# Edge gathers with two step buffers, and totals by cell turned on VectorE, in a graph network kernel

### Which function is being tuned?

```python
# layer 0: every edge has weights from a small MLP of its 8 radials
h = silu(silu(edge_attr_8 @ W1 + b1) @ W2 + b2) @ W3 + b3
m = product(x[src], edge_attr_4, h)              # 32 channels an edge
x = layernorm(x + x + self_product(x) + segment_sum(m, dst) / 4)   # shortened
# three convolutions: 64 taps, 8 of them nonzero for an edge
z   = einsum('nc,kco->nko', x, W)
msg = sum over 8 corners of basis[:, s] * z[src, wi[:, s]]
agg = segment_sum(msg, dst) / max(count, 1)
x   = batchnorm(leaky(agg + x @ R + b) + x)      # no leaky in the last one
# then a layernorm of the sum of the stage's input and its result
```

### Which lines change?

`xg` and `idx` get a second buffer each, by the parity of the step. The indices of a step come in one load, asked for when the gathers of two steps earlier (the same buffer) have landed. A group of gathers of step i waits for VectorE's use of that group in step i - 2. The loops of GpSimd, VectorE and SyncE get bodies of two steps. To make room, `row_hot` and `picked` move into the shared tile `big`.

The totals are turned by VectorE's 32x32 transposes. In layer 0 TensorE no longer takes part: VectorE turns the scan's result in SBUF, degrees go out with a small ScalarE copy and a second store. In a convolution one matmul with `fold` adds the four partition groups into PSUM, and VectorE turns that behind chunk 4 of the step two later. ScalarE only stores, in rows of 2 KB where it stored 128 bytes a piece, behind chunk 5 instead of chunk 3.

```diff
-        idx = sb("idx", [P, STEP], I32)
+        idx = sb("idx", [P, 2, STEP], I32)
-        xg = sb("xg", [P, STEP, CH])
+        xg = sb("xg", [P, 2, STEP, CH])
-        rts = sb("rts", [P, 8 * CELL0])
+        rts = sb("rts", [2 * CH, ROW0])
...
-            def load_indices(i, before):
-                for half in range(2):
-                    for q in (2 * half, 2 * half + 1):
-                        if due(before(q)):
-                            sp.wait_ge(x_in[q], before(q))
-                        sp.sem_inc(loads_go, 1)
-                    sp.dma_start(idx[:, 16 * half:16 * half + 16],
-                                 src_table[:, ds(i * STEP + 16 * half, 16)]).then_inc(idx_loaded[half], 16)
+            def load_indices(phase, i, par, twice):
+                for q in range(4):
+                    if due(rows_in(path, par, q, phase, twice)):
+                        sp.wait_ge(x_in[par][q], rows_in(path, par, q, phase, twice))
+                    sp.sem_inc(loads_go, 1)
+                sp.dma_start(idx[:, par, :], src_table[:, ds(i * STEP, STEP)]).then_inc(idx_loaded[par], 16)
...
+            def layer_loads(l, i, par, twice, more=True):
+                load_meta((l + 1) * STEPS + i, i, coord_table, 0, 3)
+                load_picks(l * STEPS + i, i)
+                if more:
+                    load_indices(l + 1, i + 1, 1 - par, twice)
...
-            def gather_sources(table, n, group_free, rest=STEP, picked_in=()):
+            def gather_sources(table, phase, par, twice, group_free, rest=STEP, picked_in=()):
+                pool.wait_ge(idx_loaded[par], 16 * phase * steps_of(path, par) + 8 * twice)
+                pool.sem_inc(gathers_go, 1)
                 for q in range(4):
-                    if q % 2 == 0:
-                        pool.wait_ge(idx_loaded[q // 2], 16 * (n + 1))
-                    group_free(q)
-                    pool.sem_inc(gathers_go, 1)
+                    if group_free:
+                        pool.wait_ge(*group_free(q))
+                        pool.sem_inc(gathers_go, 1)
...
-                        gather(xg[:, s, :], table, idx[:, s:s + 1]).then_inc(x_in[q], 16)
+                        gather(xg[:, par, s, :], table, idx[:, par, s:s + 1]).then_inc(x_in[par][q], 16)
...
+                def layer_gathers(i, par, twice):
+                    last = isinstance(i, int) and i == STEPS - 1
+                    free = (None if isinstance(i, int) and i < 2
+                            else lambda q: (xm_ready[2 * q + 1], l * STEPS + i - 1))
+                    gather_sources(x_rows, l + 1, par, twice, free, padded if last else STEP, path.picks)
...
             def l0_rows(i):
-                store_rows(i, slice(64, P), 8 * CELL0, 7, 16 * i)
-                act.dma_start(cells_at(first_rows, i, 2), rts[64:P, :].rearrange("p (q f) -> p q f", q=8)
+                act.wait_ge(rt_out, i + 1)
+                to = first_rows[ds(i * STEP, STEP), :].rearrange("i (h f) -> i h f", h=2)
+                act.dma_start(to[:, :, 0:HALF_F], rts[0:CH, 0:ROW].rearrange("p (h f) -> p h f", h=2)
                               ).then_inc(rows_stored, 16)
+                deg = rts[CH:2 * CH, ROW:ROW0]
+                nc.scalar.copy(deg, rts[CH:2 * CH, 0:ROW].rearrange("p (s c) -> p s c", c=CH)[:, :, 0]
+                               ).then_inc(deg_out, 1)
+                act.wait_ge(deg_out, i + 1)
+                act.dma_start(to[:, :, HALF_F:HALF0], deg.rearrange("p (h s) -> p h s", h=2)).then_inc(rows_stored, 16)
...
             def l1_step(l, i, par, with_rows):
                 for ch in range(8):
-                    if ch == 4 and with_rows:
+                    if ch == 6 and with_rows:
                         l1_rows(l, i - 2)
...
             def l1_rows(l, i):
-                n = (l + 1) * STEPS + i
-                store_rows(n, slice(0, P), P, 7, rows0(path) + 16 * (n - STEPS))
-                act.dma_start(cells_at(agg_rows, i, 4), rts[:, 0:P].rearrange("p (q f) -> p q f", q=4)
-                              ).then_inc(rows_stored, 16)
+                act.wait_ge(rt_out, (l + 1) * STEPS + i + 1)
+                act.dma_start(agg_rows[ds(i * STEP, STEP), :], rts[0:CH, 0:ROW]).then_inc(rows_stored, 16)
...
+            def turn_first(n):
+                dve.wait_ge(R_ready, n + 1)
+                if due(n):
+                    dve.wait_ge(rows_stored, 32 * n)
+                v.transpose(rts[:, 0:ROW], R[0:2 * CH].rearrange("p s i -> p (s i)")).then_inc(rt_out, 1)
+
+            def turn_layer(l, i):
+                dve.wait_ge(rt_ready, l * STEPS + i + 1)
+                dve.wait_ge(rows_stored, rows0(path) + 16 * (l * STEPS + i))
+                v.transpose(rts[0:CH, 0:ROW], ps[0:CH, 7, :]).then_inc(rt_out, 1)
...
                     if ch == 2 and with_scan:
                         scan(n - 2, prior + LINKS1, P)
+                    if ch == 4 and with_scan:
+                        turn_layer(l, i - 2)
...
-            def totals_by_cell(n, first):
+            def totals_by_cell(n):
                 pe.wait_ge(R_ready, n + 1)
-                if due(n):
-                    pe.wait_ge(rt_out, n)
-                if first:
-                    for q in range(8):
-                        tr = nc.tensor.matmul(ps[64:P, 7, CELL0 * q:CELL0 * q + CELL0], R[:, 2 * q:2 * q + 2, :].rearrange("p s i -> p (s i)"),
-                                              ident[:, 0:CELL0], start=True, stop=True, tile_position=(0, 64))
-                else:
-                    for q in range(4):
-                        tr = nc.tensor.matmul(ps[:, 7, CH * q:CH * q + CH], R[:, 4 * q:4 * q + 4, :].rearrange("p s i -> p (s i)"), fold[:],
-                                              start=True, stop=True)
-                tr.then_inc(rt_ready, 1)
+                nc.tensor.matmul(ps[0:CH, 7, :], fold[:], R[:].rearrange("p s i -> p (s i)"), start=True, stop=True,
+                                 tile_position=(0, 0)).then_inc(rt_ready, 1)
```

More of the change, by code:

```diff
@@ L37 @@
 ROW = J * CH
-CELL0 = CH + 1
-ROW0 = J * CELL0
+ROW0 = ROW + J
+HALF0 = ROW0 // 2
+HALF_F = ROW // 2
 TPW = (2, 3, 5, 6)
@@ L235, in graph_kernel @@
         xm, at = part(at, (16, GROUP, CH))
+        row_hot, at = part(at, (PK, WB, P))
+        picked, at = part(at, (J, CH))
+        assert at <= BIG
         first_own, at = part(0, (WB, ROW0))
@@ L269, in graph_kernel @@
         meta_stored, src_stored, rad_stored = sem("meta_stored"), sem("src_stored"), sem("rad_stored")
-        idx_loaded, x_in = sems("idx_loaded", 2), sems("x_in", 4)
+        idx_loaded, x_in = sems("idx_loaded", 2), [sems("x_in_even", 4), sems("x_in_odd", 4)]
         meta_loaded, carry_loaded, rad_loaded = sem("meta_loaded"), sem("carry_loaded"), sems("rad_loaded", 2)
@@ L280, in graph_kernel @@
         part_ready, R_ready, rt_ready, rt_out = sem("part_ready"), sem("R_ready"), sem("rt_ready"), sem("rt_out")
-        rows_stored = sem("rows_stored")
+        rows_stored, deg_out = sem("rows_stored"), sem("deg_out")
         agg_in = sems("agg_in", WB)
@@ L305, in rows0, with steps_of, rows_in @@
         def rows0(path):
-            return 16 * path.steps
+            return 32 * path.steps
         def last_tiles(path):
             return TILES - (path.steps - 1) * STEP if path.narrow else STEP
-        def rows_in(path, q, phase, n):
+        def steps_of(path, par):
+            return (path.steps + 1 - par) // 2
+        def rows_in(path, par, q, phase, twice):
             if phase < 0:
@@ L317, in rows_in, with whole_pairs @@
             mine = [QUART * q + r for r in range(QUART) if not (phase and q in path.picks and r == PICK)]
[L318 to L321, removed]
+            whole = 2 * steps_of(path, par)
+            earlier = rows_in(path, par, q, phase - 1, whole)
+            if isinstance(twice, int) and twice == whole:
+                padding = sum(s >= last_tiles(path) for s in mine) if (path.steps - 1) % 2 == par else 0
+                return earlier + 8 * len(mine) * whole - 16 * padding
+            return earlier + 8 * len(mine) * twice
+        def whole_pairs(begin, end):
+            return begin + 2 * ((end - begin) // 2)
         def pairs_end(path):
@@ L343, in sync_program @@
             if path.narrow:
-                sp.dma_start(idx[:, 0:16], a["src_t"][:, 0:16]).then_inc(idx_loaded[0], 16)
-                sp.dma_start(idx[:, 16:32], a["src_t"][:, 16:32]).then_inc(idx_loaded[1], 16)
+                for par in range(2):
+                    sp.dma_start(idx[:, par, :], a["src_t"][:, par * STEP:par * STEP + STEP]
+                                 ).then_inc(idx_loaded[par], 16)
                 sp.dma_start(meta[:, 5:META, :], a["sh_t"][:, 0:1, :, :].rearrange("p n c i -> p (n c) i")
@@ L467, in sync_program, with l0_loads @@
                 load_radials(0, 0)
-                load_indices(0, lambda q: 0)
+                load_indices(0, 0, 0, 0)
+                load_indices(0, 1, 1, 0)
```

(147 more changed lines are left out.)

4 lines of the change are left out of this document (1 added, 3 removed).

### What does the profiler show before the change?

One profiled execution on the slowest core, in us unless ns is written; L12 is line 12 of the kernel. 1 busy time (PEld: TensorE's weight loads), 2 busy tenths in 40 slices (PEclk: granted clock), 3 DMA queues, 4 the chain that ended last, 5 costly groups with the idle time before them and its releaser, 6 DMA issues.

```text
span 20892.6 us, 186425 instructions
## 1 busy us (share of the span) xinstructions
PE 15267.6 (73%) x56679; PEld 8258.7 (40%) x56679; DVE 11320.2 (54%) x19047; ACT 3316.7 (16%) x4009; POOL 11386.0 (54%) x12003
## 2 busy tenths in 40 slices
PE   7788888888866766767666767676766676767766
PEld 3333333333334434444433434343433444444443
DVE  5555555555555555555555555555555555555555
ACT  1111111111111111111111111111111111111111
POOL 5455555555545555555545555555554555555554
PEclk7666666766778888888888888888887888888888
DMA  1000000000011011110110000101111110001111
GB/s 33 13 14 15 15 15 15 14 15 14 15 24 16 16 16 16 16 16 16 17 24 16 16 16 16 16 16 17 16 17 23 16 16 16 16 16 16 16 16 23
DMA packets 977322, 353.01 MB, mean 17 GB/s; under 512 B 701603, under 2 KB 968820, under 8 KB 977012
## 3 DMA queue, kind: packets, MB, share of 16 engines
q0 software_dynamic: 386208, 210.78, 6.7%
q1 hardware_dynamic: 385724, 112.32, 2.5%
q10 hardware_dynamic: 205336, 29.28, 0.9%
HBM read 314.88 MB, written 36.56 MB: 17 GB/s over the span
## 4 chain that ended last, share of the span: by engine, by line
PE 51%; another core or an unknown queue 25%; issue 15%; ACT 4%; DVE 4%; ACTq 1%; DMA 0%; POOL 0%; DVEq 0%; SPq 0%; POOLq 0%
PE ps L1504 17%; PE ps L1516 16%; PE ps L1412 6%; PE ps L1527 4%; PE ps L1428 3%; ACT big L753 3%; PE ps L1401 2%; PE ps L1395 2%; DVE big L1009 1%; ACTq L760 1%; ACT big L677 1%; DVE big L1006 0%; ACT rts L654 0%; PE ps L1385 0%
## 5 line engine op out<-in xcount | busy, mean ns | idle before, releaser
L540 POOL DMA_INDIRECT xg<-x_rows,idx x8790 | 8317.0, 946 | 6289.8 <-DVE big L1203 3698.7
L1504 PE MATMUL ps<-big 128*128 128x256 f32 x18816 | 5064.3, 423 | 1040.6 <-ACT big L753 1032.6
L1186 DVE TENSOR_TENSOR big<-ps,onehot 128x1024 f32<-128x1024 f32 x2352 | 2868.3, 1220 | 5126.7 <-remote 3456.5
L1504 PEld LDWEIGHTS ps<-big 128*128 128x128 f32 x18816 | 3876.9, 212 | 2894.2 <-issue 2360.8
L540 POOL DMA_INDIRECT xg<-in_x,idx x3125 | 2979.5, 953 | 2876.4 <-issue 1837.6
L1527 PE MATMUL ps<-big,w_taps 128*32 128x512 f32 x9408 | 1570.7, 746 | 3263.1 <-issue 3246.2
L753 ACT COPY big<-ps 128x1024 f32<-128x1024 f32 x2352 | 2350.3, 1013 | 8579.1 <-PE ps L1504 5396.0
L1516 PE MATMUL ps<-xw,row_hot 128*128 128x512 f32 x8232 | 3671.3, 597 | 21.0 <-DVE picked L1195 14.2
L1412 PE MATMUL ps<-w,big 65*128 65x256 f32 x6272 | 2431.4, 528 | 166.6 <-DVE big L1009 159.3
L1516 PEld LDWEIGHTS ps<-xw,row_hot 128*128 128x128 f32 x8232 | 1544.2, 190 | 1975.7 <-issue 1945.5
L1412 PEld LDWEIGHTS ps<-w,big 65*128 65x128 f32 x6272 | 1517.5, 260 | 1877.1 <-issue 1514.1
(11 more groups left out here) (139 smaller groups left out, 6745.3 us busy)
## 6 DMA issues: line engine op xcount, KB each, us to landing
xg<-x_rows,idx POOLq DMA_INDIRECT x8790
xg<-in_x,idx POOLq DMA_INDIRECT x3125
row_of<-pick_rows SPq DMA_DIRECT2D x294, 128.0 KB
agg_rows<-rts ACTq DMA_DIRECT2D x294, 64.0 KB
meta<-in_coord_t SPq DMA_DIRECT2D x294, 48.0 KB
idx<-in_src_t SPq DMA_DIRECT2D x784, 8.0 KB
big<-in_rad SPq DMA_DIRECT2D x196, 64.0 KB
meta<-meta_items SPq DMA_DIRECT2D x392, 32.0 KB
```

Source lines behind the costliest of these rows:

```text
L540: return nc.gpsimd.indirect_dma_start(out=dst_tile, out_offset=None, in_=table, in_offset=bass.IndirectOffsetOnAxis(ap=index, axis=0))
L1186: v.tensor_tensor(bm[:, ring], hat_outer[:, its].rearrange("p n c b -> p n (c b)").unsqueeze(3) .to_broadcast([P, 4, 16, J]), onehot[:, it ...
L1504: tr = nc.tensor.matmul(ps[:, 2 * (ch % 2) + r // 2, 256 * (r % 2):256 * (r % 2) + 256], xm[:, at].rearrange("p a c -> p (a c)"), bm[:, at ...
```

### What were the times without the change?

| | before |
|---|---|
| median of 3 runs | 20912.76 us |
| profiled execution, its own time | 20894.39 us |
| span of the profile | 20892.6 us |
| TensorE (PE) busy | 15267.6 us, 73% |
| VectorE (DVE) busy | 11320.2 us, 54% |
| GpSimd (POOL) busy | 11386.0 us, 54% |
| ScalarE (ACT) busy | 3316.7 us, 16% |
| chain that ended last: PE / unknown queue / issue | 51% / 25% / 15% |

### What did the forecast say?

Long unbroken gather runs were taken to bound a convolution step. Convolutions -0.4 ms and layer 0 -0.1 ms took 20.91 to 20.4 ms; predicted 20400 us, range 19000 to 21600.

### Did it help?

The edit cost 2.3% of the run time.

The changed kernel takes 21371.47 us (median of 8 runs, 21342.16 to 21407.81) against 20894.73 us of the kernel before (median of 8): ratio 1.0227, 95% interval 1.0214 to 1.0239. It is slower by about 477 us.

A forecast was written before the change was run, and what follows sets the result against it.

The forecast's parts named there:

- What bounds a step: Convolution step, about 50.4 us: long unbroken gather runs on GpSimd, not waits for x rows, hold back the other engines.
- the forecast's 20 us a step: Convolutions: what long gather runs seem to cost the other engines per step; a step without waits takes some 32 us.
- Each group of gathers is still released by the same product: Gathers into x rows: VectorE's product still releases each group of eight, two steps ahead instead of one; GpSimd's work stays.
- The turn in layer 0, -0.1 ms: Layer 0, 98 steps: sixteen matmuls of 1.56 us leave the chain against a turn of about 0.6 us.
- The convolutions, -0.4 ms by the turn: Convolutions, 294 steps: VectorE's wait behind chunk 4 cuts the long run, 1 to 2 us less a step.
- The strongest way to the other side: Convolutions: totals' signal still 11 us late, VectorE stands too, 2.5 us lost per step, 21.6 ms; slower overall given 0.30.

### Why was the prediction wrong?

The forecast was a gain of 0.5 ms; the kernel lost 0.48 ms.

**What bounds a step: right, as shown in layer 0.** It was read, from a convolution, that a long unbroken run of gathers on GpSimd holds back the other engines. With only a pause put after each group of eight gathers in layer 0 (GpSimd waits until the group has landed), the changed kernel took 19115 us on a second chip, where the kernel before took 20556 us (0.93; without the pauses it was 1.023, on the first chip), and a layer-0 step fell from 71 to 49 us, though GpSimd had more to wait for. Runs of eight let the others work; a run of 32 stopped them for some 30 us. In the convolutions no run put pauses in; there the order of the times alone speaks for it (14.2 to 14.3 ms with runs of mostly 15, 14.8 to 15.8 ms with runs of 22 or 23), and the forecast's 20 us a step stays an estimate.

**"Each group of gathers is still released by the same product": wrong in layer 0, and this is the step that failed.** By the forecast GpSimd's gathers went on being released by VectorE's product on the group alone, and the index load was put at nothing. But the change also moved that load in SyncE's order, from between two loads of radials (the MLP's inputs) to behind both, and these wait for TensorE. The indices, hardly ever waited for before (104.3 us in the whole kernel), became what releases the gathers: 95 waits, 3009.4 us, in the layer-0 steps. When they come, all four groups are free, and the 32 gathers run as one block of 40 us; the engines that wait for TensorE stand until 4 to 5 us behind its end; TensorE then needs another 21 us until the second radials load, and so the next index load, may go out. Late indices make the long run, and the long run makes the indices late: with the pauses put in, and the load left where it was, GpSimd waited for indices not once from 100 to 4700 us. This is the cause of the measured loss: with that one load asked for ahead of the radials, all else of the change kept, the kernel took 20094 us on the second chip, 0.976 of the kernel before there, and layer 0 took 5.91 ms, where on the first chip it took 7.09 ms in the changed kernel and 5.98 ms before. Also on the second chip, layer 0 was 6.99 ms with the second buffers and without the turn of the totals on VectorE, and 5.85 ms with that turn and single buffers: the buffers' half of the change brought the loss.

**The turn in layer 0, -0.1 ms: not shown either way.** With only the turn put into the kernel before, layer 0 was 5.85 ms against 5.98 ms; the two are from different chips, which differ by 1.6% in the whole kernel, so that no gain is shown, but neither a cost.

**The convolutions, -0.4 ms by the turn: the sign was right (14.92 to 14.27 ms), by luck, as the reason was not.** The turn was to cut the long run of gathers in two by itself. Alone it made the convolutions the longest of all, 15.81 ms: the first group of the next step joins the run behind the cut, so that 23 gathers stand together and 7 apart, where 22 and 8 did, and VectorE has lost the time that it stands at the turn (9.3 us a step). The buffers alone changed nothing, 14.81 ms with runs of 22 and 8. Together they gave 14.27 ms: the index load, which with two buffers comes behind one more load of SyncE, holds the next step's first group back by about 5.5 us, and the run is cut twice, into 15 and 15. The gain of the pair is shown by the four kernels (neither part, each alone, both); that the second cut is the late index load is read from the idle times (956.7 us in 182 waits) and wasn't tried by itself. With the buffers alone the load has the same place, and GpSimd never waited for it in the convolutions; why it is late only beside the turn stays open. If the reading holds, the lateness that ruins layer 0 at 31 us helps here at 5 us.

**The strongest way to the other side** was that VectorE stands at the turn and prepares less: 21.6 ms. The turn alone took 21659 us on a chip where the kernel before took 20556 us, so this cost is real, but with the second buffers beside it the convolutions got shorter. That the 21.37 ms measured lie near these 21.6 ms is chance: the loss came from the index load in layer 0, at which the forecast did not look.

### What carries over to other kernels?

When a change moves a load in an engine's queue of DMA starts, read what the loads now ahead of it wait for: a load behind another engine's progress releases its users in a burst. And look at how gathers lie in time, not only at their sum: here a wait of 2.3 us after each eight of them made layer 0 some 2 ms shorter in the changed kernel, and 1 ms shorter than with the index load in time and no pauses (4.90 against 5.91 ms). No run has such pauses in the convolutions, or in the kernel before.

### What did the runs show of the hardware?

GpSimd's indirect DMAs follow one another every 1.25 us (0.94 us and 0.30 us between). In runs of eight with a pause behind each the others go on (a layer-0 step of 49 us). Behind some 10 us without a pause, waits for TensorE begin to end late: in the run that starts at 2988.15, by 4.5 us for a matmul recorded as done at 2997.96, whose ScalarE step starts at 3002.47, and by 28 us for a matmul recorded as done at 3005.1, released at 3033.42, five microseconds after the last gather of the run. ScalarE's steps reached TensorE at once in the same time (an activation that ends at 3003.85 is followed by a matmul at 3003.99), and SyncE's DMA starts lie 4 to 5 us apart (3003.85, 3008.07, 3012.97). The DMA engines are only 5 to 17% busy from 3010 to 3028, so bandwidth doesn't explain it. What carries the delay stays open.

TensorE's own instructions also come late, in part at least. In a convolution of the changed kernel eight matmuls of L1545 take 1.99 us; about the end of the run of 15 gathers that starts at 10027.06, single ones start 1.4 to 2.1 us apart, with nothing to wait for that the profile shows:

```profile
10032.41 1.99 PE L1545 MATMUL ps<-big 128*128 128x256 f32 x8
...
10044.13 0.38 PE L1545 MATMUL ps<-big 128*128 128x256 f32 x1 [1.44 <-issue]
...
10045.56 0.38 PE L1545 MATMUL ps<-big 128*128 128x256 f32 x1 [1.06 <-issue]
...
10047.67 0.59 PE L1545 MATMUL ps<-big 128*128 128x256 f32 x1 [1.73 <-issue]
```

For the 28 us in layer 0 it can't be told whether TensorE's work is late or only its signal: by the Trainium skill's page "Perfetto Trace Analysis", in its summary of the profiler window per engine type, the end of a TensorE record is an estimate, and the propagation of semaphores is hidden. No run here shows the true ends.

The pause that undid it is one landing: 2.2 to 2.3 us of idling behind the end of the eighth gather's record. The Trainium skill's page "DMA: Bandwidth & Descriptors", in the section on the anatomy of one DMA, gives a fixed cost of about 2.0 us for a DMA's setup and completion. The pauses lie near it; how much of a landing falls within the 0.94 us of the gather's own record no run here shows.

The granted clock of TensorE was 1.0 (2.4 GHz) up to 3004; it fell to 0.50 (1.2 GHz) by 3006, after TensorE had been busy for 0.96 us of the 4 us up to 3004. It stayed there through the standing, and was back at 1.0 from 3046, after TensorE had worked for 11.84 of the 12 us since 3034. So the part of a step behind a long run of gathers begins at half clock: two matmuls of L1446 took 2.08 us there (3034.16) and 1.02 us at full clock (3049.76).
